# A macaron block: attention stacks loaded at two places, and both expert rows added on VectorE

## What was changed

- The projection loads the first stack alone, in six loads, one every second tile from tile 14 on. The ones for the first stack are loaded at tile 0. Attention begins by loading the ones for the other three stacks and the whole of stacks 1 and 2, ahead of sending the first maxima.
- The first pass multiplies 96 rows of q and k in place of 98, so no zero rows are filled or loaded.
- The projection's SyncE no longer waits for all stores at its end; each load of a stack waits for the stores of its own batch. The store buffers `rT_hi`, `rT_mid` and `rT_lo` are now kept through attention.
- The first expert row was scaled by ScalarE and added by GpSimd. Now VectorE does both in one instruction, as it already did for the second row.

```diff
@@ -857,14 +857,15 @@
         self.qk_dram = qk_dram
         self.q = [sb(f"q{i}", [ROWS, HG, S]) for i in range(RING)]
         self.k = [sb(f"k{i}", [ROWS, HG, S]) for i in range(RING)]
-        self.zeros, self.ones = sb("zeros", [HG * TB, P]), sb("ones", [HG * TB, P])
+        self.ones = sb("ones", [HG * TB, P])
         self.filled = sems.new("st_filled")
         self.loaded = [sems.new(f"st_loaded{i}") for i in range(RING)]
         self.ones_in = [sems.new(f"st_ones_in{i}") for i in range(RING)]
         self.stored = [sems.new(f"st_stored{u}") for u in range(RTS)]
+        self.rT_hi, self.rT_mid, self.rT_lo = (
+            ctx.enter_context(nc.sbuf_tensor(f"st_rT_{part}", [P, RTS, 2 * KD, 2 * P], BF16)) for part in ("hi", "mid", "lo"))
 
     def fill(self, pool):
-        pool.memset(self.zeros[:], 0.0).then_inc(self.filled, 1)
         pool.memset(self.ones[:], 1.0).then_inc(self.filled, 1)
 
     def row(self, stack, part):
@@ -881,7 +882,7 @@
         for u in range(RTS):
             sp.wait_ge(self.stored[u], 48 * len(range(u, TB // 2 * (batch + 1), RTS)))
 
-    def load(self, sp, g, b, which=range(8)):
+    def load(self, sp, g, b, which=range(6)):
 
         issue = 0
         for qk, stack in ((0, self.q[b]), (1, self.k[b])):
@@ -894,10 +895,6 @@
                 issue += 1
                 if issue - 1 in which:
                     sp.dma_start(stack[HD * first:HD * (first + n), :, :].rearrange("p h s -> p (h s)"), src).then_inc(self.loaded[b], 16)
-
-        for part in range(2):
-            if issue + part in which:
-                sp.dma_start(self.row(self.q[b], part), self.zeros[:]).then_inc(self.loaded[b], 16)
 
 
 def projection_phase(nc, cst, x_sb, rstd, nmr, w_mix, y_dram, v_sb, qkv_hi, qkv_lo, qk_dram, stacks):
@@ -925,9 +922,7 @@
         by_sin = sb("by_sin", [P, 2, QK])
         roped = sb("roped", [P, 2, QK])
 
-        rT_hi = sb("rT_hi", [P, RTS, 2 * KD, 2 * P], BF16)
-        rT_mid = sb("rT_mid", [P, RTS, 2 * KD, 2 * P], BF16)
-        rT_lo = sb("rT_lo", [P, RTS, 2 * KD, 2 * P], BF16)
+        rT_hi, rT_mid, rT_lo = stacks.rT_hi, stacks.rT_mid, stacks.rT_lo
         rT_rest = sb("rT_rest", [P, 2, 2 * KD, P])
         ps_xT = [pb(f"ps_xT{i}", [P, KD, P]) for i in range(2)]
         ps_qk = [pb(f"ps_qk{i}", [P, QK]) for i in range(2)]
@@ -940,7 +935,7 @@
             sem("rT_ready"), sem("rhi_ready"), sem("rest_ready"), sem("rmid_ready"), sem("rlo_ready"))
         stored = stacks.stored
         y_in = [sem(f"y_in{i}") for i in range(YB)]
-        weighted, begun, mixed, stats_own, var_ready = sem("weighted"), sem("begun"), sem("mixed"), sem("stats_own"), sem("var_ready")
+        begun, mixed, stats_own, var_ready = sem("begun"), sem("mixed"), sem("stats_own"), sem("var_ready")
         block = ctx.enter_context(nc.Block())
 
         def tiles(eng, step):
@@ -970,27 +965,26 @@
                     to = qk_dram[part, b, :, :, 2 * P * u:2 * P * (u + 1)]
                     sp.dma_start(to.rearrange("c r s -> r c s"), rT[:, pair % RTS, :, :]).then_inc(stored[pair % RTS], 16)
 
-            def load_stack(g, quarter):
-                if quarter == 0:
-                    stacks.wait_stored(sp, g // NG)
-                stacks.load(sp, g, g, range(2 * quarter, 2 * quarter + 2))
+            def load_first_stack(part):
+                if part == 0:
+                    stacks.wait_stored(sp, 0)
+                stacks.load(sp, 0, 0, range(part, part + 1))
 
             def step(t, u):
                 if is_tile(t + AHEAD + 3):
                     load_y(t + AHEAD + 3)
                 if t >= 5 and t % 2 == 1:
                     store((t - 5) // 2)
-                if t >= 12 and t % 2 == 0 and (t - 12) // 8 < RING - 1:
-                    load_stack((t - 12) // 8, (t - 12) % 8 // 2)
+                if t >= 14 and t % 2 == 0 and (t - 14) // 2 < 2 * len(RUNS):
+                    load_first_stack((t - 14) // 2)
+                if t == 0:
+                    sp.wait_ge(stacks.filled, 1)
+                    stacks.load_ones(sp, 0)
 
             for t in range(2):
                 load_y(t)
-            sp.wait_ge(stacks.filled, 2)
-            for i in range(RING):
-                stacks.load_ones(sp, i)
             tiles(sp, step)
             store(NT // 2 - 1)
-            stacks.wait_stored(sp, B - 1)
 
         @block.gpsimd
         def _(pool):
@@ -998,10 +992,6 @@
             stacks.fill(pool)
             own.then_wait(pool.memset(minus_half[:], -0.5))
 
-            def mix_first(t):
-                pool.wait_ge(weighted, t + 1)
-                pool.tensor_tensor(x_sb[:, t, :], yb[:, t % YB, 0, :], x_sb[:, t, :], ALU.add).then_inc(begun, 1)
-
             def norm_factors_of(i):
                 four = slice(4 * i, 4 * i + 4)
                 pool.wait_ge(var_ready, i + 1)
@@ -1024,8 +1014,6 @@
             def step(t, u):
                 if t % 4 == 1 and is_tile(t + 3):
                     norm_factors_of((t + 3) // 4)
-                if is_tile(t + AHEAD + 1):
-                    mix_first(t + AHEAD + 1)
                 if is_tile(t):
                     add(t, u % 2)
                 if is_tile(t - 3):
@@ -1060,6 +1048,11 @@
 
             moments_of = Moments(dve, stats_own, stats, mv, x_sb, rstd, nmr)
 
+            def mix_first(t):
+                dve.wait_ge(y_in[t % YB], 16 * (t // YB + 1))
+                dve.scalar_tensor_tensor(x_sb[:, t, :], yb[:, t % YB, 0, :], w_mix[:, 0, t:t + 1], x_sb[:, t, :],
+                                         ALU.mult, ALU.add).then_inc(begun, 1)
+
             def mix_second(t):
                 dve.wait_ge(begun, t + 1)
                 dve.scalar_tensor_tensor(x_sb[:, t, :], yb[:, t % YB, 1, :], w_mix[:, 1, t:t + 1], x_sb[:, t, :],
@@ -1070,6 +1063,8 @@
                     x_low(t + 1, (u + 1) % 2)
                 if is_tile(t):
                     turn_angles(t, u % 2)
+                if is_tile(t + AHEAD + 1):
+                    mix_first(t + AHEAD + 1)
                 if is_tile(t + AHEAD):
                     mix_second(t + AHEAD)
                 if is_tile(t - 2):
@@ -1086,11 +1081,6 @@
 
         @block.scalar
         def _(act):
-            def weigh(t):
-                act.wait_ge(y_in[t % YB], 16 * (t // YB + 1))
-                first = yb[:, t % YB, 0, :]
-                act.activation(first, first, ACT.Copy, scale=w_mix[:, 0, t:t + 1]).then_inc(weighted, 1)
-
             def normalise(t, b):
                 act.wait_ge(moments, t // 4 + 1)
                 wait(act, xT_ready, t - 1)
@@ -1118,8 +1108,6 @@
 
             def step(t, u):
                 b = u % 2
-                if is_tile(t + AHEAD + 1):
-                    weigh(t + AHEAD + 1)
                 if is_tile(t + 2):
                     normalise(t + 2, b)
                 if is_tile(t + 1):
@@ -1213,7 +1201,7 @@
         ctx_out, ctx_turned, recip_ready = sem("ctx_out"), sem("ctx_turned"), sem("recip_ready")
         block = ctx.enter_context(nc.Block())
         NGR = B * NG
-        LOADS = 16 * (2 * len(RUNS) + 2)
+        LOADS = 16 * 2 * len(RUNS)
 
         def groups(eng, group):
 
@@ -1262,11 +1250,16 @@
                 for part in range(2):
                     sp.dma_start(stacks.row(q_st[b], part), max_row[:, part, :]).then_inc(max_in[b], 16)
 
+            for i in range(1, RING):
+                stacks.load_ones(sp, i)
+                if i < RING - 1:
+                    stacks.load(sp, i, i)
             send_max(0, 0)
 
             def group(g, b):
                 if not (isinstance(g, int) and g > NGR - RING):
                     wait(sp, scored, N2 * g)
+                    stacks.wait_stored(sp, (g + RING - 1) // NG)
                     stacks.load(sp, g + RING - 1, (b + RING - 1) % RING)
                 if not is_last(g):
                     send_max(g + 1, (b + 1) % RING)
@@ -1390,7 +1383,7 @@
 
                 h, i, k0, nk = UNITS1[r]
                 free(n)
-                pe.matmul(ps_m[bank][:, 0:nk], q_st[b][:, h, P * i:P * i + P], k_st[b][:, h, k0:k0 + nk],
+                pe.matmul(ps_m[bank][:, 0:nk], q_st[b][0:MAX_ROW, h, P * i:P * i + P], k_st[b][0:MAX_ROW, h, k0:k0 + nk],
                           start=True, stop=True).then_inc(passed, 1)
 
             def turn_max(g, b, n, bank):
```

## What the kernel has to compute

```python
x = L0_attn_hidden_states                                   # (4, 1024, 256) float32
x = x + 0.5 * ffn(layernorm(x), gate_w, w_gate, w_up, w_down)   # 8 experts of width 176, top 2
x = x + attn(layernorm(x), Wq, Wk, Wv, Wo)                      # 16 heads of 16, causal, rotary
x = x + 0.5 * ffn(layernorm(x), gate_w, w_gate, w_up, w_down)

# inside attn
q, k, v = proj(Wq), proj(Wk), proj(Wv)
q, k = rope(q), rope(k)
probs = softmax(q @ k.T / sqrt(16) + causal)
return (probs @ v) @ Wo.T
```

## The kernel as it stood

| | |
|---|---|
| median of 3 runs | 1334.66 us (1330.2 to 1340.44) |
| profiled execution, its own time | 1337.31 us |
| span of the profiled execution | 1335.6 us |
| busy in the span: PE, DVE, ACT, POOL | 79%, 67%, 49%, 45% |
| first `y_dram` load after the ramp's two, and first matmul of attention | 337.67 us, 486.91 us |
| first row of maxima sent | 512.42 us |
| projection, 350 to 370 us: DVE, POOL, PE busy | 19.86, 19.49, 15.93 of 20.00 us |
| projection, 390 to 410 us: DVE, POOL, PE busy | 9.43, 8.80, 10.24 of 20.00 us |
| 470 to 490 us: DVE, POOL, PE busy | 3.81, 3.29, 2.36 of 20.00 us |

### One profiled run, no edit

How to read it: one execution, slowest core, us unless ns; L and a number is a source line. 1 busy time by engine, 2 the same in 40 slices (tenths; PEclk the granted TensorE clock), 3 DMA queues, 4 the chain that set the end, 5 groups by cost and what they waited for, 6 DMA issues and landing times. The chain is left out here.

```text
span 1335.6 us, 24134 instructions
## 1 busy us (share of the span) xinstructions
PE 1053.7 (79%) x6860; PEld 655.8 (49%) x6860; DVE 898.1 (67%) x2939; ACT 652.1 (49%) x1346; POOL 600.1 (45%) x759
## 2 busy tenths in 40 slices
PE   2747988882858638999999999999887559988850
PEld 1226887782746502333333333333283148877750
DVE  5895444443968649988899898899186974344436
ACT  1502555452646413666767666666765105454530
POOL 1913777774868610222222222222306506777750
PEclk9968999996989956999999999999988788999985
DMA  6701333323455521111211111200005202222329
GB/s 221 231 1 36 97 97 99 98 78 104 118 160 163 158 81 41 48 57 51 63 58 61 56 56 53 63 32 2 1 1 173 85 4 86 90 94 96 96 99 323
DMA packets 85998, 118.03 MB, mean 88 GB/s; under 512 B 13278, under 2 KB 66284, under 8 KB 82672
## 3 DMA queue, kind: packets, MB, share of 16 engines
q1 hardware_dynamic: 59904, 71.36, 17.3%
q0 software_dynamic: 13632, 33.59, 7.9%
q10 hardware_dynamic: 12336, 11.54, 2.6%
HBM read 75.74 MB, written 43.78 MB: 89 GB/s over the span
## 5 line engine op out<-in xcount | busy, mean ns | idle before, releaser
L1376 ACT ACTIVATE a_probs<-a_ps_s 128x1024 f32<-128x1024 f32 (+3 forms) x384 | 294.1, 813 | 172.5 <-PE a_ps_s L1408 171.5
L1291 POOL TENSOR_SCALAR_AFFINE_SELECT a_probs<-a_probs 128x256 f32<-128x256 f32 x256 | 103.0, 409 | 368.5 <-ACT a_probs L1376 365.9
L1309 DVE CUSTOM_DVE_ANT_0 a_unused<-a_ps_m,const_sb 128x128 bf16<-128x128 f32 (+3 forms) x512 | 234.3, 486 | 26.5 <-PE a_ps_m L1393 16.6
L1393 PE MATMUL a_ps_m<-st_k,st_q 98*128 98x512 bf16 (+3 forms) x768 | 219.3, 344 | 32.4 <-PEq L155 25.0
L357 POOL DMA_INDIRECT v_sb<-xn_dram,f_token_i x142 | 146.1, 1029 | 134.8 <-DVE f_token_i L517 88.4
L1311 DVE TENSOR_REDUCE a_max_a<-a_ps_m 128x1 f32<-128x512 f32 x256 | 175.9, 687 | 13.9 <-PE a_ps_m L1393 13.6
L1408 PE MATMUL a_ps_s<-st_q,st_k 98*128 98x512 bf16 (+3 forms) x768 | 180.3, 329 | 1.5 <-ACT a_probs L1376 1.4
L527 DVE TENSOR_TENSOR f_h<-f_ps_gu,f_sg 128x176 f32<-128x176 f32 x142 | 48.5, 342 | 184.6 <-ACT f_sg L619 184.6
L1393 PEld LDWEIGHTS a_ps_m<-st_k,st_q 98*128 98x128 bf16 x768 | 68.0, 98 | 204.5 <-DVE a_max_a L1311 55.6
L362 POOL DMA_INDIRECT y_dram<-v_sb,f_pair_i x142 | 144.3, 1016 | 49.1 <-issue 39.5
L1421 PE MATMUL a_ps_ctx<-a_probs,a_v_st 128*32 128x512 f32 (+3 forms) x1536 | 163.6, 498 | 1.3 <-POOL a_probs L1291 0.9
(11 more groups left out here) (185 smaller groups left out, 2145.3 us busy)
## 6 DMA issues: line engine op xcount, KB each, us to landing
xn_dram<-v_sb ACTq DMA_DIRECT2D x64, 128.0 KB, 2.9
p_yb<-y_dram SPq DMA_DIRECT2D x32, 256.0 KB, 2.9
v_sb<-y_dram SPq DMA_DIRECT2D x32, 256.0 KB, 4.3
st_q<-qk_dram SPq DMA_DIRECT2D x16, 384.0 KB
st_k<-qk_dram SPq DMA_DIRECT2D x16, 384.0 KB
qk_dram<-p_rT_hi SPq DMA_DIRECT2D x16, 256.0 KB, 3.2
qk_dram<-p_rT_mid SPq DMA_DIRECT2D x16, 256.0 KB, 3.9
qk_dram<-p_rT_lo SPq DMA_DIRECT2D x16, 256.0 KB, 9.2
```

The costliest lines, as they stand in the source:

```text
L1291: pool.affine_select(out=tri, in_=tri, compare_op=ALU.is_ge, fill=zero, base=0, pattern=[[0, 2], [1, P]], channel_multiplier=-1).then_inc( ...
L1309: dve.tensor_tensor_reduce(unused[:, bank, 0:nk], ps, cst("mask")[:, HALF - nk:HALF], 1.0, NEG, ALU.add, ALU.max, at).then_inc(taken, 1)
L1376: act.activation(probs[:, s % 4, :, 0:nq], ps_s[s % 2][:, :, 0:nq], ACT.Exp, scale=float(HD) ** -0.5).then_inc(exp_done, 1)
L1393: pe.matmul(ps_m[bank][:, 0:nk], q_st[b][:, h, P * i:P * i + P], k_st[b][:, h, k0:k0 + nk], start=True, stop=True).then_inc(passed, 1)
```

## Measured

Change in run time: +0.94%.

The changed kernel takes 1349.0 us (median, 1343.88 to 1353.83) against 1337.4 us for the kernel before in the same session; the ratio is 1.0094, with a 95% interval of 1.0069 to 1.0119. The forecast was 1317 us, faster. The profiled execution has a span of 1345.7 us.

The account below looks back on a forecast made before the run. It took VectorE and SyncE's in-order queue to bound the projection by turns. 1334.7 - 24 regained + 8 for VectorE, moved loads free, gave 1319, taken as 1317 us for a calmer queue; range 1302 to 1335.

Parts of the forecast that it names:

- behind that work, at the cost of nothing: Start of attention: two stacks load while VectorE works through the first scores, about 25 us before the first maxima; cost nothing.
- The step on VectorE: Projection: one more multiply-add per tile, estimated at 0.6 us, 14 us at most, charged at 8 us.
- The count of 23 paying tiles: Projection: expert rows' transfers set the pace in the first nine tiles, so about 23 pay 0.6 us each.
- 24 us back: Projection: about 16 of 17.65 us regained at the end and 8 of 11.92 us in the middle.
- a calmer queue elsewhere: Outside the summed terms: the forecast taken as 1317 us where the sum gave 1319.
- The rival that was named: Projection and attention's start: VectorE pays 23 us, only 4.68 us return, maxima wait 5 us: 1358 us; slower by over 1% 0.08.
- minus 24, nothing, and 8: Terms for projection transfers regained, stack loads moved to attention's start, and VectorE's added work, in us.

## Afterwards

### Why the prediction was wrong

**The main cause.** The largest loss is at attention's start, counted from TensorE's first matmul of attention to its first one of the second pass. It grew from 32.2 to 58.7 us, and a single wait of TensorE takes 27.05 us of it. The change put the loads of stacks 1 and 2 at the head of attention, ahead of the small transfers that the second pass needs (the ones of the later stacks and the first maxima). These loads are slow, and all that is issued behind them is late. With nothing changed but the loads cut into transfers of 16 rows each, attention's start fell to 33.6 us and the kernel to 1323.2 us, from 1349.0. The second loss is VectorE's: 16.4 us of the projection, which is counted from its first load of expert rows to attention's first matmul. The projection's transfers gained 35.5 us, more than either loss but not more than both: with the first expert row back on ScalarE and GpSimd, and the slow loads left, the kernel took 1329.9 us, 0.6% under the kernel before. With the loads cut as well it took 1299.3 us.

**The step that failed: "behind that work, at the cost of nothing".** The forecast said that the two stacks load while VectorE works through the first scores for about 25 us, so they cost nothing. The cover was sized rightly; 24.8 us pass from attention's first matmul at 470.5 us to the end of the first pass. The transfers were not sized at all. Stacks 1 and 2, issued from 471.56 us on, and the ones behind them end at 522.37 us: 51 us, twice the cover. What the step put at nothing cost 26.5 us. The trace of before had what was needed. It loads stack 3 alone in attention, from 513.61 us on, and a window around that (DMA share and GB/s at its end) reads:

```profile
512.00:535.00 23.00, 21.88 (x117) 8.11 (x120) 20.53 (x73) 11.02 (x15) 3.23 (x8) 0.76 0.20 62
```

1.5 MB at 62 GB/s is some 25 us for one stack, an estimate, and so some 50 us for two.

**Why the loads are slow.** Over the change's first 25 us of attention 28% of the DMA engines are busy and move 82 GB/s. A load is one transfer of 3, 2 or 1 parts, with 16 rows of 8 KB in each; where it has 3 or 2, that number is its slowest dimension. Issued as 3, 2 or 1 transfers of 16 rows, the same bytes keep all engines busy and move 137 GB/s from 473 to 493 us, in place of 26% busy and 79 GB/s. The loads of one part had 16 rows as their slowest dimension already. In the trace of the changed kernel all engines are busy for half a microsecond behind the issue of each of them, and 17 to 20% of the engines between these bursts. The Trainium skill, "DMA: Bandwidth & Descriptors", section "Why a DMA increments its semaphore by 16 and not by 1", says that a transfer issued from SyncE or ScalarE runs on the largest number of engines up to 16 that divides the slowest dimension above 1 of both its sides, and takes the lowest-numbered ones. By that rule the loads of three parts run on three engines, those of two on two of the same three, and those of one part on sixteen. The busy shares agree, between the bursts (three of 16 engines are 19%) and in them; which engines they were is not seen in any view here.

**Moving the ones would not have mended it.** With all ones issued ahead of the stacks, TensorE waited 12.42 us for stack 1 and then 16.80 us for the maxima, attention's start took 61.1 us and the kernel 1342.6 us. What was slow was the queue, not one transfer in it.

**The step on VectorE had its sign right and its size wrong.** The forecast took 0.6 us for the added multiply-add, charged 8 us in all, and said that GpSimd's add going away might shorten the other one. The added one took 474 ns. The other did not get shorter, it grew from 712 to 1459 ns. The count of 23 paying tiles was right; the price of one was not, 1.2 us in place of 0.6. With the old transfers VectorE's part cost 7.0 us of projection, with the new ones 16.4 us (155.6 against 139.2).

The reason is on the timeline of after (start us, us):

```profile
384.02 0.47 DVE L1053 SCALAR_TENSOR_TENSOR x_sb<-p_yb,w_mix,x_sb 128x256 f32<-128x256 f32 x1
384.18 1.47 POOL L1010 TENSOR_TENSOR p_roped<-p_by_cos,p_by_sin 128x512 f32<-128x512 f32 x1 [1.58 <-DVE p_by_sin L1042]
384.42 1.51 DVE L1058 SCALAR_TENSOR_TENSOR x_sb<-p_yb,w_mix,x_sb 128x256 f32<-128x256 f32 x1
385.60 1.34 POOL L1004 TENSOR_TENSOR st_rT_lo<-p_rT_rest,st_rT_mid 128x512 bf16<-128x512 f32 x1
385.85 0.68 DVE L1047 TENSOR_TENSOR p_rT_rest<-p_ps_rT,st_rT_hi 128x512 f32<-128x512 f32 x1
```

and on that of before:

```profile
385.71 0.75 POOL L1003 TENSOR_TENSOR x_sb<-p_yb,x_sb 128x256 f32<-128x256 f32 x1
385.92 0.82 DVE L1065 SCALAR_TENSOR_TENSOR x_sb<-p_yb,w_mix,x_sb 128x256 f32<-128x256 f32 x1
386.41 1.47 POOL L1020 TENSOR_TENSOR p_roped<-p_by_cos,p_by_sin 128x512 f32<-128x512 f32 x1
386.66 0.68 DVE L1059 TENSOR_TENSOR p_rT_rest<-p_ps_rT,p_rT_hi 128x512 f32<-128x512 f32 x1
```

VectorE's multiply-add reads both its rows from SBUF, and where it started inside one of these GpSimd adds it ended only after that add. After, that is the rotary add of 1.47 us: it runs to 385.65, and the multiply-add ends at 385.93. The same holds in each of the 23 tiles from 335.8 to 434.3 us: the multiply-add ends 0.27 to 0.29 us behind the rotary add. Before, it was GpSimd's short add of 0.75 us: it ran to 386.46, the multiply-add ended at 386.74, and the rotary add began behind it. GpSimd's short add, which the change took away, was what kept the long one off. VectorE's subtraction with one input in PSUM takes 0.68 us in both traces, though a GpSimd instruction runs beside it. With both multiply-adds moved ahead of the last rotary product, and nothing else, the second took 486 ns, the projection 141.8 us in place of 155.6, and the kernel 1334.5 us. GpSimd waits in the other order: its rotary add took 1.47 us where it started 0.16 us into a multiply-add, as in the rows of after, and 1.29 us in that run, where it started behind them. The Trainium skill, "SBUF — State Buffer", section "Who interferes with whom", says that a VectorE instruction with two SBUF inputs contends with a GpSimd one that reads SBUF, that the lock on the shared ports is exclusive and goes by the order of issue, and that with at most one SBUF input, outside the two-port modes, there is no contention. All three agree with these rows and times.

**The gains were real, and larger than said.** The forecast took 24 us back: some 16 us at the end of the projection, with no zero rows, no wait for the last stores and no held buffer, and 8 us in its middle. With the transfers changed alone the projection is 35.5 us shorter (139.2 against 174.7): 19.0 us at its end, 12.8 us in its middle and 3.8 us in its first tiles. For those first tiles the forecast had nothing; the kernel before spends 5.58 us there issuing the ones of four stacks, ahead of the third load of expert rows. The wait of TensorE ahead of attention fell from 25.04 to 6.93 us in the change. The 2 us taken off for a calmer queue elsewhere did not come: from the first matmul of the second pass to the end both traces take 816.5 us.

**The rival that was named.** The strongest way to the other side had the first maxima wait "some 5 us" behind the two stacks. That was the right place and too small a number: TensorE stood 27 us for what was behind the two stacks. It was set out as a rest risk, where a rate from the windows would have made it a term of the sum.

The sum as the traces have it: the transfers take 35.5 us off the projection and add 26.7 us at attention's start, VectorE's part adds 16.4 us, and together that is 7.6 us more, where the traces of before and after differ by 7.3 us over this stretch. The forecast had minus 24, nothing, and 8 in their places. The medians of all runs differ by 11.6 us; of that, 2.8 us of the profiled pair lie ahead of the projection, and the rest of the gap is not explained by the traces.

### What to carry to other kernels

When a load moves to a new place, size it before calling it covered: bytes over the rate that the trace shows for that same kind of load, against the cover, and then list what is issued behind it on the same queue and who waits for it. Where a load shows few busy DMA engines in its window, look at its shape: giving the slowest dimension 16 entries took 25.8 us off this kernel, and with the first expert row back on ScalarE and GpSimd as well it ran in 1299.3 us, 2.5% under the kernel before. Before giving VectorE work with two SBUF inputs, see which GpSimd instruction will be running when it starts, and what the removed work had been keeping apart.

### What the runs showed of the hardware that was not expected

- A VectorE multiply-add of 128x256 float32 with both tensors in SBUF took 474 to 486 ns free of GpSimd, and 1459 ns when it started inside a GpSimd add of 1.47 us. It stands still rather than slows down: in 23 of 23 tiles it ended 0.27 to 0.29 us behind that add. The GpSimd add, started behind the beginning of a multiply-add, took 1.47 us in place of 1.29.
- Stack loads, most of their bytes in transfers with a slowest dimension of 3 or 2, kept 26% of the DMA engines busy at 79 GB/s; cut into 16 rows each, the same data came at 137 GB/s with all of them busy. The rate rose less than the busy share (1.7 times against 4), so each engine moved less than half as much in a unit of time. Yet the bursts of the one-part loads moved 262 to 311 GB/s over half a microsecond with all engines busy. Why was not tried.
- A small transfer is as late as what stands ahead of it on the queue. In the changed kernel the 8 KB of ones landed 24.3 us after their issue at most, and 1.8 us at least.
